# Moving the key path of sparse attention into the routing front: projection, rotation, split and two-batch block keys

**Trace summary.** The page is one execution under the profiler, slowest core; times in us unless marked ns, Lnnn a source line. Parts: engine busy times, 40 slices in busy tenths (PEclk is TensorE's granted clock), DMA queues, the critical chain, the costliest instruction groups (busy, mean ns, idle before and its releaser), DMA issues. The chain is left out here.

```text
span 3968.6 us, 56774 instructions
## 1 busy us (share of the span) xinstructions
PE 2864.9 (72%) x17473; PEld 2219.3 (56%) x17474; DVE 1802.8 (45%) x6032; ACT 944.5 (24%) x2133; POOL 1036.4 (26%) x1303
## 2 busy tenths in 40 slices
PE   3508889889889888889988888885999999400000
PEld 3506666557567566567666566653999999400000
DVE  7775454444544544545444544541333333333333
ACT  1102323322322322332332332331333333100000
POOL 0025022022021021121121120100333333477776
PEclk9996777877877787787687787786999999755555
DMA  3116335335235235235235335323555555444444
GB/s 119 53 47 147 69 75 105 58 71 107 55 76 104 53 81 100 54 86 97 55 88 90 62 88 84 68 51 149 165 169 170 170 169 169 135 124 125 125 124 116
DMA packets 287401, 401.97 MB, mean 101 GB/s; under 512 B 37533, under 2 KB 211878, under 8 KB 287037
## 3 DMA queue, kind: packets, MB, share of 16 engines
q1 hardware_dynamic: 191835, 230.89, 28.5%
q0 software_dynamic: 38448, 102.82, 8.5%
q10 hardware_dynamic: 57010, 67.19, 4.8%
HBM read 227.75 MB, written 174.20 MB: 101 GB/s over the span
## 5 line engine op out<-in xcount | busy, mean ns | idle before, releaser
L915 POOL DMA_INDIRECT xs_d<-xnb,idx x384 | 369.9, 963 | 1785.1 <-DMA xnb<-xn_d 1662.4
L1396 DVE TENSOR_REDUCE m<-ps 128x1 f32<-128x512 f32 (+2 forms) x768 | 359.0, 507 | 461.9 <-PE ps L1021 454.4
L1016 PE MATMUL ps<-kst,qst 80*128 80x512 f32 (+3 forms) x1024 | 475.0, 494 | 116.3 <-DVE m L1396 103.6
L1040 PE MATMUL ps<-qst,kst 82*128 82x512 f32 (+3 forms) x1024 | 478.3, 501 | 30.9 <-ACT p1T L1221 19.7
L533 POOL COPY wtile<-w_gate_up 128x512 f32 x416 | 243.2, 614 | 663.3 <-PE psG L501 391.9
L630 POOL DMA_INDIRECT yk<-y_d,idx x384 | 372.4, 970 | 153.2 <-issue 97.5
L501 PE MATMUL psG<-xT,wtile 128*128 128x128 f32 x3328 | 406.8, 276 | 0.0
L970 PEld LDWEIGHTS psA<-kf,lod 128*128 128x128 f32 x2048 | 388.4, 297 | 3.9 <-DVE split L1333 2.9
L501 PEld LDWEIGHTS psG<-xT,wtile 128*128 128x128 f32 x3328 | 389.0, 192 | 0.4 <-DVE xT L569 0.3
L970 PE MATMUL psA<-kf,lod 128*128 128x16 f32 x2048 | 387.2, 345 | 2.1 <-DVE split L1333 2.1
L1221 ACT ACTIVATE p0T<-ps 128x512 f32<-128x512 f32 x256 | 150.7, 597 | 973.5 <-PE ps L1045 970.8
(11 more groups left out here) (167 smaller groups left out, 4068.4 us busy)
## 6 DMA issues: line engine op xcount, KB each, us to landing
xrow<-xs_d SPq DMA_DIRECT2D x208, 256.0 KB, 2.7
y_d<-yrow ACTq DMA_DIRECT2D x208, 256.0 KB, 2.1
qst<-q_split SPq DMA_DIRECT2D x128, 256.0 KB, 10.1
kst<-k_split SPq DMA_DIRECT2D x128, 256.0 KB, 11.7
k_split<-split SPq DMA_DIRECT2D x64, 256.0 KB, 2.3
q_split<-split SPq DMA_DIRECT2D x64, 256.0 KB, 2.2
xin<-in_x SPq DMA_DIRECT2D x16, 512.0 KB, 6.1
xn_d<-xnorm SPq DMA_DIRECT2D x16, 512.0 KB, 2.9
```

Source lines behind the costliest of these rows:

```text
L915: nc.gpsimd.indirect_dma_start(xs_d, bass.IndirectOffsetOnAxis(ap=idx[:, t, k:k + 1], axis=0), xnb[:, t, :], None).then_inc(s_sc, 16)
L1016: nc.tensor.matmul(ps1[:, j, at:at + n], qst[c][0:80, h, P * t:P * t + P], kst[c][0:80, h, 0:n], start=True, stop=False)
L1040: nc.tensor.matmul(ps2[:, j, at:at + n], kst[c][0:82, h, P * t:P * t + P], qst[c][0:82, h, P * t:S], start=True, stop=False)
L1396: ins = nc.vector.tensor_reduce(m[:, heads[0], t:t + 1], ps1[:, j, at:at + n], AX.X, ALU.max)
```

**Old kernel.**

| | before |
|---|---|
| median of 3 runs | 3973.28 us |
| the runs' range | 3967.99 to 3974.79 us |
| the profiled execution: its own time, and its span | 3970.41 us, 3968.6 us |
| TensorE busy | 2864.9 us, 72% |
| VectorE busy | 1802.8 us, 45% |
| ScalarE busy | 944.5 us, 24% |
| GpSimd busy | 1036.4 us, 26% |
| mean granted TensorE clock | 0.79 |

**Task.**

```python
xn = _layernorm(x, axis=-1)
# attention, per batch
q, k, v = (x @ W.T).reshape(b, s, H, D).transpose(0, 2, 1, 3)   # x is xn; one W each
q, k = _rope(q, k)                        # q*cos + rotate_half(q)*sin, the same for k
k1 = k.reshape(b, H, n1, G * D) @ k_lod1.T                      # G = 32, n1 = 16 block keys
# the block keys' scores with q choose up to 8 blocks a query; 128 local keys are added
scores = where(attend, einsum('bhqd,bhkd->bhqk', q, k) * SCALE, -inf)
out = softmax(scores) @ v;  out = out @ W_o.T
# feed-forward on xn
scores = sigmoid(xf @ gate_weight.T)      # 6 of 32 experts a token, from 4 of 8 groups
routed = sum over chosen experts of weight * (silu(g) * u @ dn.T)
shared = silu(xf @ shared_gate_w.T) * (xf @ shared_up_w.T) @ shared_down_w.T
return x + attention + routed + shared
```

**Modification.** The key projection, rotation, split and the block keys leave the attention stage. The front does them after each batch's logits, from the `xT0` it holds: TensorE projects into one bank `psK`, ScalarE copies it out, VectorE shuffles, GpSimd multiplies with cos and sin and subtracts, ScalarE makes the high part and GpSimd the low part. Both parts of all batches go to DRAM. The block keys of a pair of batches and both units are 32 accumulating products of 64 columns; they stay in SBUF as `K.k1`. The attention stage loads its key stacks from what the front stored. The constants `wk` and `lod` are loaded in the front.

```diff
@@ front
+            sp.dma_start(wk[:], A.WkT.rearrange("(k p) n -> p k n", p=P)).then_inc(s_kc, 16)
+            sp.dma_start(cos[:], A.cos).then_inc(s_kc, 16)
+            sp.dma_start(sin[:], A.sin).then_inc(s_kc, 16)
+            sp.wait_ge(s_lz, 1)
+            for h in range(HU):
+                sp.dma_start(lod[HD * h:HD * h + HD, :, HD * h:HD * h + HD], A.lod1).then_inc(s_kc, 16)
...
@@ front, scalar, in the body of a batch, after the scores
+                    for cc in range(2):
+                        act.wait_ge(s_kp, 2 * b + cc + 1)
+                        if not isinstance(b, int) or b > 0:
+                            act.wait_ge(s_kf, 2 * b + cc - 1)
+                        nc.scalar.copy(kraw[:, cc, :], psK[:]).then_inc(s_kr, 1)
+                    if not isinstance(b, int) or b > 0:
+                        high_parts(b - 1, 1 - c)
+                    if c == 0 and (not isinstance(h, int) or h > 0):
+                        block_keys(h - 1)
+            def high_parts(b, bb):
+                for cc in range(2):
+                    act.wait_ge(s_kf, 2 * b + cc + 1)
+                    if not isinstance(b, int) or b > 0:
+                        act.wait_ge(s_kst[cc], 32 * b)
+                    nc.scalar.copy(ksp[:, cc, 0, :], kf[:, cc, bb, :]).then_inc(s_kh, 1)
...
@@ front, gpsimd (new)
+            def rotate(b, bb, h):
+                for cc in range(2):
+                    u = 2 * b + cc
+                    pool.wait_ge(s_kr, u + 1)
+                    if not isinstance(u, int) or u > 0:
+                        pool.wait_ge(s_kf, u)
+                    nc.gpsimd.tensor_tensor(kr1[:], kraw[:, cc, :], cos[:], ALU.mult).then_inc(s_kt, 1)
+                    pool.wait_ge(s_ks, u + 1)
+                    nc.gpsimd.tensor_tensor(kr2[:], kshuf[:, cc, :], sin[:], ALU.mult).then_inc(s_kt, 1)
+                    pool.wait_ge(s_kt, 2 * u + 2)
+                    pool.wait_ge(s_bk, h)
+                    if not isinstance(b, int) or b > 1:
+                        pool.wait_ge(s_kl, u - 3)
+                    pool.sem_inc(s_kpass, 1)
+                    nc.gpsimd.tensor_tensor(kf[:, cc, bb, :], kr1[:], kr2[:], ALU.subtract).then_inc(s_kf, 1)
+                for cc in range(2):
+                    u = 2 * b + cc
+                    pool.wait_ge(s_kh, u + 1)
+                    if not isinstance(b, int) or b > 0:
+                        pool.wait_ge(s_kst[cc], 32 * b)
+                    nc.gpsimd.tensor_tensor(ksp[:, cc, 1, :], kf[:, cc, bb, :], ksp[:, cc, 0, :], ALU.subtract).then_inc(s_kl, 1)
...
@@ front, tensor: at the end of logits(b, c), and at the end of the body of a pair
+                for cc in range(2):
+                    pe.wait_ge(s_kr, 2 * b + cc)
+                    for k in range(KD):
+                        ins = nc.tensor.matmul(psK[:], wk[:, k, P * cc:P * cc + P], xT[:, c, k, :], start=(k == 0), stop=(k == KD - 1))
+                    ins.then_inc(s_kp, 1)
+            def block_keys(h):
+                pe.wait_ge(s_kf, 4 * h + 4)
+                pe.wait_ge(s_bc, h)
+                for g in range(32):
+                    ins = nc.tensor.matmul(psB1[:, 0:4 * NB], lod[:, g, :], kf[:].rearrange("p c b (n g) -> p (c b) n g", g=32)[:, :, :, g],
+                                           start=(g == 0), stop=(g == 31))
+                ins.then_inc(s_bk, 1)
...
@@ front, vector, after the routing of the batch before
+            def shuffle(b):
+                for cc in range(2):
+                    dve.wait_ge(s_kr, 2 * b + cc + 1)
...
+                    nc.vector.stream_shuffle(kshuf[:, cc, :], kraw[:, cc, :],
+                                             [(i // HD) * HD + (i + HD // 2) % HD for i in range(32)]).then_inc(s_ks, 1)
@@ attention
-            loads += [(lod[HD * h:HD * h + HD, :, HD * h:HD * h + HD], A.lod1) for h in range(HU)]
...
-                project(f"K{c}", b, wk, P * c)
                 project(f"Q{c}", b, wq, P * c)
-            def block_keys(b, c):
-                pe.wait_ge(s_k, 2 * b + c + 1)
-                o, ready = fill(f"k1_{c}", b)
-                for g in range(32):
-                    ins = nc.tensor.matmul(o[:, 0:NB], lod[:, g, :], kf[:].rearrange("p (n g) -> p g n", g=32)[:, g, :],
-                                           start=(g == 0), stop=(g == 31))
-                ins.then_inc(ready, 1)
...
-                            rotate(b + 1, 0, "K", kf, 2, s_k)
...
-                            rotate(b + 1, 1, "K", kf, 2, s_k)
```

More of the change, by code:

```diff
@@ L28, with front @@
 EPS = 1e-5
-def front(nc, x, gate_wT, gate_bias, tri, ident, tok_iota, xn_d, xs_d, tab_d, K):
+def front(nc, x, gate_wT, gate_bias, tri, ident, tok_iota, xn_d, xs_d, tab_d, ks_d, A, K):
     ctx = ExitStack()
@@ L78, in front @@
         eqw = sb("eqw", [P, TB, TOPK, E], F32)
+        wk = sb("wk", [P, KD, D], F32)
+        lod = sb("lod", [P, 32, P], F32)
+        cos = sb("cos_front", [P, S], F32)
+        sin = sb("sin_front", [P, S], F32)
+        kraw = sb("kraw", [P, 2, S], F32)
+        kshuf = sb("kshuf", [P, 2, S], F32)
+        kr1 = sb("kr1", [P, S], F32)
+        kr2 = sb("kr2", [P, S], F32)
+        kf = sb("kf", [P, 2, 2, S], F32)
+        ksp = sb("ksp", [P, 2, 2, S], F32R)
         psT = ps("psT", [P, 2, S], F32)
@@ L82, in front @@
         psR = ps("psR", [P, 2, S], F32)
+        psK = ps("psK", [P, S], F32)
+        psB1 = ps("psB1", [P, S], F32)
+        s_lz = sem("lod_cleared")
+        s_kc = sem("key_consts_loaded")
+        s_kp = sem("keys_projected")
+        s_kr = sem("raw_keys_in_sbuf")
+        s_ks = sem("keys_shuffled")
+        s_kt = sem("key_products_ready")
+        s_kf = sem("keys_rotated")
+        s_kh = sem("key_high_part_ready")
+        s_kl = sem("key_low_part_ready")
+        s_kst = [sem(f"key_split{c}_stored") for c in range(2)]
+        s_bk = sem("block_keys_in_psum")
+        s_bc = sem("block_keys_copied")
+        s_kpass = sem("wait_passed_keys")
         s_c = sem("consts_loaded")
@@ L124, in _, with rows_out, keys_out @@
                     sp.dma_start(xin[:, TB * b:TB * b + TB, :], x_v[g, j]).then_inc(s_x[j], 16)
-            with sp.Fori(0, B // 2) as h:
+            def rows_out(b, c):
+                sp.wait_ge(s_xn, b + 1)
+                sp.dma_start(xn_v[bass.ds(b, 1)].rearrange("o p t n -> p (o t) n"), xnorm[:, c]).then_inc(s_xst[c], 16)
+            def keys_out(b):
                 for c in range(2):
-                    b = 2 * h + c
-                    sp.wait_ge(s_xn, b + 1)
-                    sp.dma_start(xn_v[bass.ds(b, 1)].rearrange("o p t n -> p (o t) n"), xnorm[:, c]).then_inc(s_xst[c], 16)
+                    sp.wait_ge(s_kh, 2 * b + c + 1)
+                    sp.wait_ge(s_kl, 2 * b + c + 1)
+                    sp.sem_inc(s_kpass, 1)
+                    for i in range(2):
+                        sp.dma_start(ks_d[bass.ds(b, 1), c, i].rearrange("o h d t -> (o h d) t"),
+                                     ksp[:, c, i, :].bitcast(F32)).then_inc(s_kst[c], 16)
+            rows_out(0, 0)
+            rows_out(1, 1)
+            keys_out(0)
+            with sp.Fori(1, B // 2) as h:
+                for c in range(2):
+                    rows_out(2 * h + c, c)
+                    keys_out(2 * h + c - 1)
+            keys_out(B - 1)
+            for c in range(2):
+                sp.wait_ge(s_kst[c], 32 * B)
             for c in range(2):
@@ L152, in body @@
                                          ACT.Sigmoid).then_inc(s_sc, 1)
+                    for cc in range(2):
[14 more added lines that the diff above has]
+            def block_keys(h):
+                act.wait_ge(s_bk, h + 1)
+                nc.scalar.copy(K.k1[:, :, bass.ds(2 * h, 2), :], psB1[:, 0:4 * NB].rearrange("p (c b n) -> p c b n", c=2, b=2)).then_inc(s_bc, 1)
             body(0)
@@ L156, in _ @@
                 body(h)
+            high_parts(B - 1, 1)
+            block_keys(B // 2 - 1)
+        @block.gpsimd
+        def _(pool):
+            nc.gpsimd.memset(lod[:], 0.0).then_inc(s_lz, 1)
+            pool.wait_ge(s_kc, 16 * (3 + HU))
+            def rotate(b, bb, h):
[19 more added lines that the diff above has]
+                    nc.gpsimd.tensor_tensor(ksp[:, cc, 1, :], kf[:, cc, bb, :], ksp[:, cc, 0, :], ALU.subtract).then_inc(s_kl, 1)
+            rotate(0, 0, 0)
+            rotate(1, 1, 0)
+            with pool.Fori(1, B // 2) as h:
+                for c in range(2):
+                    rotate(2 * h + c, c, h)
         @block.tensor
@@ L194, in body @@
                     ranks(2 * h + c, c)
+                block_keys(h)
+            pe.wait_ge(s_kc, 16 * (3 + HU))
             transposes(0, 0)
@@ L240, in normalise @@
                 ins.then_inc(s_xn, 1)
+            def shuffle(b):
+                for cc in range(2):
+                    dve.wait_ge(s_kr, 2 * b + cc + 1)
+                    if not isinstance(b, int) or b > 0:
+                        dve.wait_ge(s_kf, 2 * b + cc - 1)
```

(100 more changed lines are left out.)

9 lines of the change are left out of this document (3 added, 6 removed).

**Predicted.** The prediction took TensorE to bound the attention and VectorE the front's loop before the change. From 3973 us it took off 455 for the attention and added 170 for the front, about 3690, stated as 3710 for the clock, range 3620 to 3820.

**Outcome.** Change in run time: -4.3%.

The changed kernel takes 3800.53 us (median of 4 runs, 3797.85 to 3803.78) against 3972.65 us before (4 runs). The ratio is 0.957, with a 95% interval of 0.955 to 0.959: 172 us faster. Forecast were 3710 us and a range of 3620 to 3820 us, so the direction and the range held, and the gain was 262 us by the forecast and 172 us on the chip.

What follows compares the result with a forecast made beforehand.

Steps and rivals of the forecast that it cites:

- the attention is bound by TensorE: Attention stage: TensorE bounds, busy 1636 of 1900 us at clock 0.79, with VectorE less than half.
- latencies that the key work had covered take some 50 us back: Attention stage: delays formerly hidden by the key work reappear and cost some 50 us of the gain.
- gains about 455 us: Attention stage: net gain of about 455 us, from 450, 30 and 25 us less some 50 us.
- VectorE's lighter load: Attention stage: key rotations leave VectorE, behind which TensorE waits (55 us before one shape of score products); credited 30 us.
- 28 us of about 152 a batch: Attention stage: block keys (24 us) and key projection (4 us) leave each batch, 16 times, 450 us.
- loses about 170 us: Front: eight pairs add about 155 us and the constants' loads some 15 us, a loss of about 170 us.
- the attention's start without the `lod` load: Start of the attention stage: no longer loading `lod` there was credited with 25 us.
- a ring: Front's loop: GpSimd's next rotated keys wait for the block product's reads; a pair takes about 37 us instead of 18.
- GpSimd was charged with 9 us: Front's loop, per pair: GpSimd's two low parts and six rotation steps, about 1.1 us each, take 9 us.
- TensorE's block product with 13: Front's loop, per pair: one block product of 64 records, at 0.19 to 0.23 us each, takes about 13 us.
- somewhat lower: TensorE's clock: a denser TensorE may be granted a somewhat lower clock, so 3710 us instead of about 3690.
- The way to slower: Attention bound by VectorE and ScalarE exchange returns only 150 us; GpSimd at 2 us a step costs 230: 4050 us, slower 0.05.

**Why the prediction held, and why the gain fell short.**

**The main cause of the gain.** The attention lost its block-key products, 387 us of TensorE's busy time, and its key projections, 68 us; the stage came out 343 us shorter, from its first transposes to its last sums. What lies ahead of it grew by 176 us. The two make the gain: 167 us between the two traces, 172 us between the medians. That the attention is bound by TensorE was right only in part. In the kernel before, with the second unit's block product cut to 1 of its 32 products, the time fell by 124 us, and with the first unit's cut in the same way by 49 us, where TensorE was busy 174 us less in either.

**The step that was mis-sized: "latencies that the key work had covered take some 50 us back", in an attention that "gains about 455 us".** It gained 343 us: TensorE's busy time in the stage fell by 462 us (2124 to 1662 us), and its idle time rose by 119 us (311 to 430 us). The new and longer waits are 115.6 us before the block scores, 33 us for ScalarE's exponentials (51.9 against 19.3), 14 us for the maxima's load and 14 us for VectorE's maxima, less 52 us of a wait for `selT`, the transposed selection, that went. The prediction had put 30 us to its credit for VectorE's lighter load; the wait for its maxima grew instead (118.1 against 103.6 us).

The largest of these waits is VectorE's turn to the next batch, its jump back to the head of the loop, in which it stands still for 10.8 to 12.6 us. The kernel before had the same still stretch, of 13.2 us, but the profile put it down to TensorE's block-key product. That it is the turn was shown in two ways: with two batches written out to a turn the changed kernel took 3737 us, 63 us less; with 2.5 MB of loads moved away from the turn the stretch fell to 3.3 us and the kernel took 3722 us, 78 us less, while the same move in the kernel before, where the product covers the turn, left VectorE's wait at 206 us and made the kernel 94 us slower. In each stretch the traces have one 8 KB packet of instructions; VectorE goes on 1.4 to 2.3 us after its end, and under the loads it starts 7.5 to 9.6 us into the stretch, without them 1.3 to 1.6 us. The Trainium skill ("Runtime: NRT & Kernel Launch", section "Instruction fetch mechanics") says that a taken branch to a target outside the loaded instructions has to fetch them by DMA before execution goes on. The packet in every stretch, and the stretch's dependence on other loads, agree with it.

**"28 us of about 152 a batch" leave the stage.** A batch became 19.7 us shorter (148.1 to 128.4). A product on the bounding engine is worth its length only if nothing else takes place beside it that then has to be waited for. Two things did: VectorE's turn beside the second unit's product, and beside the first unit's the storing and reloading of the stacks, behind which the row maxima's small load was waited for 123 us when that product alone was cut.

**The front "loses about 170 us": the time to the attention's first transposes grew by 176, but not by the terms given.** The loop itself, from the first to the last copy of its ranks, grew by 148 us (141.1 to 289.5), where 155 were forecast; what lies ahead of it grew by 25 us, where 15 were, and what lies behind it, with the last block product in it, by 3 us. The 25 us credited for the attention's start without the `lod` load were too many: TensorE's wait for the constants there fell by 10.5 us (98.2 to 87.7). The forecast saw a ring: GpSimd may not write a pair of batches' rotated keys before the block product has read the last ones, and the next pair's transposes, logits, projections and GpSimd steps hang on that. A pair takes 38.6 us, 37 forecast. GpSimd was charged with 9 us of it and TensorE's block product with 13. The product takes 7.35 us at the higher clock, at which seven of eight ran. The two projections of a batch were put at 6 us together, with their copies; at the lower clock each takes 3.8 us and its copy 0.6. With GpSimd's operations narrowed to 16 columns only 27 us came back, and TensorE was still busy 209 of 266 us at a clock of 0.70. So GpSimd's steps are the smaller part of what the front costs; that the rest is TensorE's transposes, logits and two-step projections through one bank is argued from this and was not tested by cutting them. Errors of opposite sign cancelled; the total was partly luck.

**The clock** was left at a word, "somewhat lower" in the attention. There it did not fall (0.78 before, 0.82 after, from 600 to 2500 us of each). It fell in the front: 1.00 before, with TensorE busy 84 of 140 us, and 0.71 after, with 202 of 288 us. In the run with the narrowed GpSimd operations one projection's four records took 1.98 us and another's 3.78 us, which are the two levels of the clock, 2.4 and 1.2 GHz. Why it fell was not tested.

**The way to slower** needed GpSimd at 2 us a step, where it measured 1.29 us, and an attention that gives back 150 us, where it gave 343.

**What to carry to other kernels.**

Before taking work off the bounding engine, ask of each piece what stands still beside it on the other engines: an idle stretch put down to that engine can hide a cost of the waiting engine's own, such as the turn of a long loop, which appears in full once the cover is gone. Keep large loads away from such a turn, or turn less often, and test the move in the very kernel it is meant for. Small loads that gate the next stage, like row maxima, should not stand behind stacks in one queue.

**What the runs showed of the hardware that was not expected.**

- VectorE's turn of its loop over batches took 10.8 to 12.6 us under 2.5 MB of loads and 3.3 us without. In each of the 13 turns one 8 KB packet of instructions was moved and ended 1.4 to 2.2 us before VectorE went on; with the DMA engines quiet it was the only packet of the stretch. TensorE ran on without a gap in the same place of its own loop, and ScalarE paused 0.3 us, for TensorE.
- Some of VectorE's operations that read and write SBUF slowed beside GpSimd's: normalising 256 columns from 0.41 to 1.14 us on average, a 32-column comparison from 0.18 to 0.92 us, and back to 0.41 and 0.18 us once GpSimd's were narrowed. A reduction of 128 columns stayed at 0.29 us throughout. The slowest normalising took 1.41 us and the slowest comparison 1.27 us, so the time added stayed below one GpSimd operation of 1.29 us, and the smallest operations lose most in proportion. The Trainium skill ("SBUF — State Buffer", section "SBUF: two separate sides") says that GpSimd and those of VectorE's operations that run in a two-port mode or read two SBUF inputs share a pair of ports as an exclusive lock, held for a whole instruction. The trace agrees in that some operations wait up to 1.1 us and others, such as the reduction, never.
- A block product of 64 columns cost the same as one of 16: 13.9 and 13.8 us for 64 records at the clock's lower level, and the one of 64 columns 7.35 us at the higher. The weight loads were busy 64.5 us beside the products' 65.4, which fits a pace set by the loading of weights.
